# Linear attention: squares of the queries summed per head by two 512-column products per block, and turned by VectorE

**Profiler page.** The page is one execution under the profiler, slowest core; times in us unless marked ns, Lnnn a source line. Parts: engine busy times, 40 slices in busy tenths (PEclk is TensorE's granted clock), DMA queues, the critical chain, the costliest instruction groups (busy, mean ns, idle before and its releaser), DMA issues. The chain is left out here.

```text
span 3449.2 us, 92273 instructions
## 1 busy us (share of the span) xinstructions
PE 2982.3 (86%) x37027; PEld 2106.0 (61%) x37027; DVE 1996.2 (58%) x3687; ACT 1331.7 (39%) x2517; POOL 466.8 (14%) x738
## 2 busy tenths in 40 slices
PE   6779998988699997999987859698988979987999
PEld 3357774434377785777755427363574647765887
DVE  3656665946555554888846659563342545545666
ACT  2446663123254442555524420240351333423333
POOL 2223431010000001333313420000000000000000
PEclk8889999987799998999997979798989989998999
DMA  2021112300121102111100003140001520002332
GB/s 74 2 69 51 51 53 83 129 29 15 27 69 43 49 25 56 46 43 46 43 10 16 2 6 117 64 146 7 28 1 43 173 71 1 1 1 74 110 129 98
DMA packets 125843, 181.22 MB, mean 53 GB/s; under 512 B 19666, under 2 KB 94738, under 8 KB 121490
## 3 DMA queue, kind: packets, MB, share of 16 engines
q1 hardware_dynamic: 125620, 178.02, 16.7%
HBM read 171.21 MB, written 4.68 MB: 51 GB/s over the span
## 5 line engine op out<-in xcount | busy, mean ns | idle before, releaser
L117 PE MATMUL banks<-x_high,w_high 128*128 128x512 f32 x800 | 319.4, 399 | 38.7 <-DVEq L2059 12.8
L272 POOL TENSOR_TENSOR diag<-sb_ident,rstd 128x512 f32<-128x512 f32 x68 | 70.8, 1041 | 1892.8 <-DVE rstd L309 1892.8
L117 PE MATMUL banks<-x_high,w_low 128*128 128x512 f32 x800 | 315.2, 394 | 0.0
L117 PE MATMUL banks<-x_low,w_high 128*128 128x512 f32 x800 | 315.1, 394 | 0.0
L108 DVE TENSOR_TENSOR h_low<-h,h_high 128x512 fp32r<-128x512 f32 x232 | 159.7, 692 | 187.0 <-ACT h L1985 109.4
L232 ACT ACTIVATE sq<-cen 128x1024 f32<-128x1024 f32 x68 | 71.9, 1057 | 424.9 <-DVE cen L279 424.9
L117 PEld LDWEIGHTS banks<-x_high,w_high 128*128 128x128 f32 x800 | 152.2, 190 | 89.4 <-issue 18.0
L117 PE MATMUL banks<-ctx_high,w_high 128*128 128x258 f32 x512 | 159.1, 311 | 35.9 <-DVE pt L1431 18.2
L117 PEld LDWEIGHTS banks<-x_high,w_low 128*128 128x128 f32 x800 | 152.1, 190 | 33.1
L117 PEld LDWEIGHTS banks<-x_low,w_high 128*128 128x128 f32 x800 | 152.5, 191 | 29.0
L1283 PE MATMUL banks<-sb_ident,p 128*128 128x128 f32 x1024 | 140.4, 281 | 33.1 <-DVE k_t L1392 17.5
(11 more groups left out here) (451 smaller groups left out, 7165.8 us busy)
## 6 DMA issues: line engine op xcount, KB each, us to landing
ctx<-in_ctx_t SPq DMA_DIRECT2D x128, 257.0 KB, 2.7
rows<-in_ctx SPq DMA_DIRECT2D x32, 1024.0 KB
gate<-scratch_gates SPq DMA_DIRECT2D x36, 512.0 KB, 4.1
gate<-scratch_gates SPq DMA_DIRECT2D x16, 1024.0 KB
w<-in_L_ffn_Wgu SPq DMA_DIRECT2D x36, 256.0 KB, 2.7
w<-in_L_ffn_w SPq DMA_DIRECT2D x16, 512.0 KB, 5.5
q<-in_L_ffn_up_weights SPq DMA_DIRECT2D x7, 1024.0 KB, 4.6
q<-in_L_ffn_down_weights SPq DMA_DIRECT2D x7, 1024.0 KB, 4.6
```

The source lines that it names most:

```text
L117: ins = pe.matmul(to, w, x, start=(n == 0), stop=(n == last))
L272: nc.gpsimd.tensor_tensor(diag[:, t % 2, :, :], bcast(core.ident[:, :], 4), bcast(rstd[:, 4 * t:4 * t + 4], P, 2), ALU.mult).then_inc(diag ...
```

**Old kernel.**

| what | before |
| --- | --- |
| time, median of 3 runs (lowest to highest) | 3455.43 us (3450.46 to 3456.03) |
| the profiled execution's own time | 3451.22 us |
| its span | 3449.2 us |
| TensorE matmul busy (PE) | 2982.3 us, 86% of the span |
| TensorE weight load busy (PEld) | 2106.0 us, 61% |
| VectorE (DVE) / ScalarE (ACT) / GpSimd (POOL) busy | 1996.2 / 1331.7 / 466.8 us |

**Computes.**

```python
def rms_norm_multihead(x, weight):
    x32 = x.astype(jnp.float32)
    normed = x32 * jax.lax.rsqrt(jnp.mean(x32 * x32, axis=-1, keepdims=True) + EPS)
    return normed.astype(x.dtype) * weight
B, L, D = X.shape
H, d = q_norm_w.shape
K = X.reshape(B, L, H, d)
Q = rms_norm_multihead((X @ Wq.T).reshape(B, L, H, d), q_norm_w)
V = rms_norm_multihead((X @ Wv.T).reshape(B, L, H, d), v_norm_w)
W = jnp.cumsum(jnp.einsum('blhd,blhe->blhde', K, V), axis=1)
out = jnp.einsum('blhd,blhde->blhe', Q, W).reshape(B, L, D)
```

**Patch.** The 128 small products per block, each with 32 tokens of the squares as weights and two columns of a head mask, become two products per block with a head mask `w_heads` as weights and all 512 tokens as columns. The mask is 128x128 per chunk and has columns of zeros, so each of the four 32-row groups of the result holds 16 head sums and 16 zeros. The result fills PSUM bank `t`, and VectorE transposes it in 32x32 blocks into `q_sums` in SBUF. GpSimd builds `w_heads` at the start of the stage, and TensorE waits for it before its first product. The squares of blocks 2 and 3 move to between the values; the scores, which use banks 0 to 3, wait for all four transposes.

```diff
+        q_mask, w_heads = sb("q_mask", P, KC, 4), sb("w_heads", P, KC, 4, S)
+        q_sums = sb("q_sums", P, NG, 4, S)
...
+            nc.gpsimd.memset(w_heads[:, :, :, :], 0.0).then_inc(w_cleared, 1)
+            pool.wait_ge(w_cleared, START + 1)
+            for c in range(KC):
+                nc.gpsimd.tensor_copy(w_heads[:, c, :, 2 * c:2 * c + 2],
+                                      core.consts["head_of_8"][:, :].rearrange("p (h n) -> p h n", n=2)).then_inc(w_made, 1)
             nc.gpsimd.tensor_tensor(q_mask[:, :, :], bcast(core.consts["head_of_4"][:, :], KC),
                                     bcast(qw[:, :], 4, 2), ALU.mult).then_inc(q_masked, 1)
...
             def squares(t):
                 pe.wait_ge(q_squared, START + t + 1)
-                for g in range(4 * t, 4 * t + 4):
-                    to = sum_bank[:, g * 16:(g + 1) * 16].rearrange("p (n b) -> p n b", b=4)
-                    for c in range(KC):
-                        for b in range(4):
-                            at = (g % 4) * GT + b * S
-                            for hh in range(4):
-                                ins = pe.matmul(to[hh * S:(hh + 1) * S, 2 * c:2 * c + 2, b],
-                                                q_sq[t % 2][:, c, at:at + S],
-                                                core.consts["head_of_8"][:, 2 * hh:2 * hh + 2], start=True, stop=True)
+                for c in range(KC):
+                    ins = pe.matmul(core.psum[t], w_heads[:, c, :, :].rearrange("p h n -> p (h n)"), q_sq[t % 2][:, c, :],
+                                    start=(c == 0), stop=(c == KC - 1))
                 ins.then_inc(q_summed, 1)
...
             pe.wait_ge(loaded, START + 16 * loads)
+            pe.wait_ge(w_made, START + KC)
             for i in range(3):
                 values(i)
             squares(0)
             squares(1)
             for i in range(3, PAIRS):
                 values(i)
-            squares(2)
-            squares(3)
+                if i in (4, 6):
+                    squares(i // 2)
+            pe.wait_ge(q_turned, START + NB)
             scores(0)
             scores(1)
...
-            act.wait_ge(q_summed, START + NB)
-            nc.scalar.activation(q_std[:, :, :, :], sum_bank[:, 0:NG * 16].rearrange("p (g n b) -> p g n b", n=QUADS, b=4),
-                                 ACT.Sqrt, bias=core.eps[:, 1:2], scale=1.0 / DH).then_inc(q_rooted, 1)
+            act.wait_ge(q_turned, START + NB)
+            nc.scalar.activation(q_std[:, :, :, :], q_sums[:, :, :, 0:QUADS].rearrange("p g b n -> p g n b"), ACT.Sqrt, bias=core.eps[:, 1:2], scale=1.0 / DH).then_inc(q_rooted, 1)
...
+            def turn_sums(t):
+                dve.wait_ge(q_summed, START + t + 1)
+                nc.vector.transpose(q_sums[:, 4 * t:4 * t + 4, :, :].rearrange("p g b n -> p (g b n)"), core.psum[t])\
+                  .then_inc(q_turned, 1)
+
             for i in range(PAIRS):
                 sum_v(i)
                 if i >= 1:
                     scale_v(i - 1)
+                if i in (2, 3, 5, 7):
+                    turn_sums((2, 3, 5, 7).index(i))
             scale_v(PAIRS - 1)
```

More of the change, by code:

```diff
@@ L2571, in two @@
             return [sb(f"{name}{j}", *shape) for j in range(2)]
-        q_mask = sb("q_mask", P, KC, 4)
+        q_mask, w_heads = sb("q_mask", P, KC, 4), sb("w_heads", P, KC, 4, S)
+        q_sums = sb("q_sums", P, NG, 4, S)
         q_sq, v_sq = two("q_sq", P, KC, BLK), two("v_sq", P, 32, DH)
@@ L2578, in linear_attention @@
         p, o_tok, o_t = two("p", P, 16, S), two("o_tok", P, 4, 2 * S), two("o_t", P, KC, GT)
-        (block, loaded, q_masked, padded, zeroed, q_squared, q_summed, q_rooted, q_inverted, v_made, v_squared,
+        (block, loaded, w_cleared, w_made, q_turned, q_masked, padded, zeroed, q_squared, q_summed, q_rooted, q_inverted, v_made, v_squared,
          v_summed, v_rooted, v_inverted, v_scaled, v_ready, scores_ready, masked, out_ready, normed, turned,
          added) = mem.enter_context(
-            phase(core, "loaded", "q_masked", "padded", "zeroed", "q_squared", "q_summed", "q_rooted", "q_inverted",
+            phase(core, "loaded", "w_cleared", "w_made", "q_turned", "q_masked", "padded", "zeroed", "q_squared", "q_summed", "q_rooted", "q_inverted",
                   "v_made", "v_squared", "v_summed", "v_rooted", "v_inverted", "v_scaled", "v_ready", "scores_ready",
                   "masked", "out_ready", "normed", "turned", "added"))
-        sum_bank = core.psum[7]
         def v_bank(i):
```

**Outcome.** The kernel needs nearly the same time, 0.3% less.

The changed kernel took 3440.74 us (median of 6 runs, 3439.23 to 3449.77) where the kernel before took 3452.32 us (median of 6 runs, 3449.66 to 3456.03). The ratio is 0.997 with a 95% interval of 0.9957 to 0.9982, so by the ratio the kernel is faster by 10.4 us, between 6.2 and 14.8. The profiled execution took 3441.3 us, its span is 3439.3 us.

What follows compares the result with a forecast made beforehand. TensorE's queue up to the first score product, then VectorE's unchanged chain, was taken as the bound: 23.7 + 3.1 - 7.2 - 2.6 - 3.4 = 13.6 us off 3455.4 gives 3441.8, predicted as 3442 us, range 3436 to 3447.

Steps and rivals of the forecast that it cites:

- TensorE's queue up to the first score product sets the end: Whole stage: the end follows TensorE's queue to the first score product, then VectorE's unchanged chain per group of tokens.
- The new products at 1.8 us a block, 7.2 us in all: Squares on TensorE: two 512-column products per block, about 1.8 us each block, four blocks adding 7.2 us.
- Four transposes for which VectorE has room: VectorE: four 128x512 transposes, at most 1.2 us each, with room for three of them between the value products.
- A start 2.6 us late through the wait for the head weights: Stage start: TensorE waits for GpSimd's head weights until near 1801.0 instead of 1798.40, costing 2.6 us.
- a slow TensorE after the longer idle start: All TensorE products at half pace: 21.6 us more, ending near 3463 us; slower than before was given 0.02.
- A tail of 3.4 us behind the last values: Before the scores: the last value block's square, sum, scaling and last transpose take 3.4 us, formerly hidden.
- 3.1 us given back by the other values: Value blocks 3 to 7: 9.0 us at the pace of the first three instead of 12.1, a gain of 3.1 us.
- the 23.7 us: Ahead of the first score product: removing the small products' two bursts on TensorE frees 23.7 us.

**Why the prediction was right, and where its sum was off.**

The prediction was that replacing the small products frees TensorE's queue ahead of the first score product, and that this sets the end of the stage. The main cause of the measured gain is indeed the form of the products that sum the queries' squares: the 1024 records of small products held TensorE's queue for 23.7 us ahead of the first score product, and the 16 records that replace them hold it for about 7.1 us. With the new form in the old order, the first score product came 12.98 us sooner than before (positions are counted from the start of the last 16 products of the stage ahead, in one trace of each kernel) and the kernel had a ratio of 0.9962 (0.9947 to 0.9977) to the kernel before; with the new order and the old form it had 1.0006 (0.9992 to 1.0019). The whole change measured 0.997 (0.9957 to 0.9982), 3440.74 us against a forecast of 3442 within 3436 to 3447. That the time is hit to 1.3 us is in part luck: the forecast gain of 13.6 us was 2 to 3 us more than the measured one (10.4 by the ratio, 11.6 by the medians), and it was taken off a time before of 3455.43 us, which with more runs became 3452.32.

Point by point:

- That TensorE's queue up to the first score product sets the end, and VectorE's chain keeps its pace behind it: right. The first score product came 12.24 us sooner, the next stage 12.65 us sooner, and the loop between them took 44.35 us instead of 44.76, with VectorE busy for 41.6 us of it.
- The new products at 1.8 us a block, 7.2 us in all: right. The squares took 3.43 us for blocks 0 and 1 and 1.82 us for each of the others up to the next product, 7.07 us.
- Four transposes for which VectorE has room, at most 1.2 us each: right; they took 0.71 us each.
- A start 2.6 us late through the wait for the head weights: right, 2.51 us. What the sum lacked is what follows from it: TensorE had been idle for 3.62 us instead of 1.12, the mean granted clock in the first three pairs of values was 0.75 instead of 1.00 (some 3 us at the lower of the two levels), and they took 6.94 us instead of 5.35, 1.6 us more. The prediction had named a slow TensorE after the longer idle start as the way to lose, at half pace all through; it came, but it was over by the first squares, after which the clock was 1.00. With the wait put behind the first three pairs, the start was back, the clock was 1.00, and the first score product came 4.18 us sooner again (ratio 0.995 to the kernel before). The Trainium skill, "TensorE: Matmul & The Clock Gate", section "What's actually happening", has the slow clock as the default that activity lifts. The traces agree in so far as the only difference ahead of the 0.75 and the 1.00 was the longer idle time and the clock rose again while products ran, but the fall came late: the idle time itself and the first 1.53 us of products behind it still had 1.00 and 0.95.
- A tail of 3.4 us behind the last values: nearly right, 3.0 us.
- 3.1 us given back by the other values: right in size. They took 9.4 us instead of 12.1, so 2.75 us. The reason was not told: 1.5 us is the first 16 records at clock 1.00 (3.62 us instead of 5.12, of which the first 2.7 us ran at 0.50), the rest comes from two waits of 0.67 us for VectorE's scaling, which fell away where the squares stand between the values.

The sum was 13.6 us; the first score product moved by 23.7 + 2.8 - 7.1 - 2.5 - 1.6 - 3.0 = 12.3 us, where rows give 12.24. The interval of the kernels' runs, 6.2 to 14.8 us, holds both. The term left out, the 1.6 us at the lower clock, is the one that failed; the tail was 0.4 us shorter than put, and the other values gave back 0.35 us less, so nothing else made up for much of it.

Where the 23.7 us came from was told rightly, in bursts with idle time between, but not why. Half of it nearly, 10.9 us, was idle time of TensorE behind groups of 128 records, which with their weight loads are 256 instructions. With half as many products of the same 32 tokens, the bursts fell from 11.5 and 12.1 to 4.8 and 4.7 us, by two groups each, and the granted clock was 1.00 in the gaps that were left, so a low clock does not make them. For every gap of these two kernels, one packet of 16 KB went over the queue that carries instructions, 2.3 to 2.6 us ahead of the next records. That TensorE waited for these instructions is the likely cause, but no run changed their delivery, so it stays open. With half as many products of 64 tokens there was no gap but each record took 29 to 48 ns, and the kernel stayed at 0.9991 (0.998 to 1.0002).

**What to carry to other kernels.**

Many tiny products can cost by their number of instructions: count records per group between the idle times marked "issue", and if the groups have a fixed size, try fewer, wide products with a mask as weights. Half the number alone is no remedy where each product then takes longer: with 64 tokens as weights it gained nothing that the runs could tell from zero. Put a wait in front of the first instruction that needs it, not at the head of the queue: here it cost 2.5 us of start and 1.7 us of clock, all of it regained, in the traces, by moving one line. A new order of the queue is worth testing without the new form: here the order had no part in the gain. And take a gain off a time before from as many runs as the result will have: three runs had put it 3 us too high.

**What the runs showed of the hardware that was not expected.**

- TensorE's rows of products with 32 tokens as weights and two columns stop for 1.58 to 2.45 us behind groups of 256 instructions. With half as many products of four columns they stop for 2.3 us, at a granted clock of 1.00. The places move with the instruction count: from gap to gap there are 21 squares, 40 values and 195 squares before and, with the squares moved between the values, 37, 16 and 203, both 256 records. One 16 KB packet of the instruction queue precedes the end of each gap by 2.3 to 2.6 us.
- A product with 64 tokens as weights came every 29 ns at the upper clock and 48 ns at the lower, one with 32 tokens every 9.1 and 14.1 ns: twice the weights cost about three times as much. Why was not tried.
- An idle time of TensorE of 3.62 us was followed by products at a mean granted clock of 0.75 over the next 6.94 us, one of 1.12 us by products at 1.00. The lower level did not come at once: 1.00 during the idle time, 0.95 in the first 1.53 us of products, then 0.50 for about 3 us while products ran, then 1.00.
